# The last FFN's input quantised by VectorE alone, for every pair of rows

## The chip, the cores and the metric

The kernel runs on one core of a Trainium2 chip. The metric is the device time of one execution in microseconds; the time of a kernel is the median of several runs. The profile of one further execution on the chip is what this document reads. Its engines are TensorE (PE for its matmuls, PEld for its weight loads), VectorE (DVE), ScalarE (ACT), GpSimd (POOL) and SyncE (SP), which issues most DMAs.

## What the kernel computes

Two layers of a gated cross-attention model over `x` (32 rows of 128 tokens, 128 features) and a context of the same shape. The change lies in the last line, in the quantising of the FFN's input:

```python
def fp4_quant_dequant(x):                       # blocks of 16 along the last dimension
    scale = max(max(abs(xb)) / 6.0, 1e-12)
    idx = searchsorted(_MID, abs(xb / scale))   # the nearest of 0, 0.5, 1, 1.5, 2, 3, 4, 6
    return _GRID[idx] * sign(xb) * scale

def fp4_linear(x, w):
    return einsum('bsk,nk->bsn', fp4_quant_dequant(x), fp4_quant_dequant(w))

def _L1_ffn_ref(x, w_gate, w_up, w_down):       # 128 -> 352 -> 128
    h = silu(fp4_linear(x, w_gate)) * fp4_linear(x, w_up)
    return fp4_linear(h, w_down)

x = x + tanh(g_xattn[0]) * _L0_xattn_ref(layernorm(x), ctx)     # 8 experts, the 2 best by ctx
x = x + tanh(g_ffn[0])   * _L0_ffn_ref(layernorm(x))            # 4 experts, gated by the 2 best
x = x + tanh(g_xattn[1]) * _L1_xattn_ref(layernorm(x), ctx, ctx)  # attention, 16 heads
x = x + tanh(g_ffn[1])   * _L1_ffn_ref(layernorm(x))
```

## The kernel before

In its first third the kernel sets up, routes rows to the eight experts of the first layer and runs their tiles; in the setup VectorE alone quantises the weights of the last FFN, piece by piece (L994 to L1003). From there to the end the other three layers run interleaved: in groups of four rows (eight groups) the gated experts, row by row the attention in four steps of four heads (a "quad"), and by pairs of rows the last FFN. There are 17 units of the last FFN: pairs 0 to 14, and rows 30 and 31 each by itself (units 15 and 16, `NUNIT - 2` and up).

Every engine executes one fixed list of steps. The list comes from a table of due times per engine (`PE_AT`, `ACT_AT`, `DVE_AT`, `POOL_AT`, `SP_AT`, with tables of their own for the tail), sorted by time; engines meet by semaphores alone. So a step that is late holds up all that stands behind it on its engine, and a step never overtakes another.

A unit's steps of the last FFN are, in their order: `f_ln` (statistics, VectorE, then GpSimd L710 and L712), `f_x0` (VectorE: normalising, block maxima, scale, reciprocal, its correction L1061), `f_x1` (GpSimd: product with the reciprocal, L642), `f_x2` (VectorE: the rounding step from the exponent, L1065 and L1066), `f_x3` (GpSimd: add L646, subtract L648, product with the scale L650), `f_xt` (TensorE transposes the quantised tile, L1485, and ScalarE copies it, L868), `f_g` and `f_u` (gate and up matmuls, L1489; ScalarE's tanh, L872), `f_gu` (VectorE, L1215 and L1221), `f_h0` to `f_h3` (the same quantising for the gated tile, with the same division between the engines), `f_ht`, `f_dn`, `store`. In units 15 and 16 VectorE does the whole quantising (L1049 to L1059).

In VectorE's order, `f_x2` of an odd pair stands behind `mask` and `combine`, that of pairs 0, 2, ... 10 behind `mask`, `combine` and `logits`; right behind `f_x2` come `max` (the score minimum `nmax`, L1168), `gated` (L1112) and `swiglu` (L1116). In ScalarE's order the exponentials of that quad (L854, four, each with an accumulator read) stand ahead of `cbc` (L820) and of the copy of `f_xt` (L868); in TensorE's order `f_xt` is followed by the transposes of the probabilities of that quad (`pt`, L1461), and these by the gate matmuls. In GpSimd's order, pairs 0, 2, ... 12 have an addition to `acc` (L675) behind `f_x3`, which waits for VectorE's product `part` (L1126). The links `link(...)` on VectorE are waits for the instruction before.

Of the kernel before, what the change touches and what calls it, by code (L numbers as in the profile page):

```python
# [7 lines left out]
int32 = mybir.dt.int32  # L8
uint32 = mybir.dt.uint32
ALU = mybir.AluOpType  # L10
# [10 lines left out]
NUNIT = len(UNITS)  # L21
# [20 lines left out]
C_ROUND = 1.5 * 2.0 ** 22  # L42
# [113 lines left out]
def flamingo_kernel(nc, x, ctx, mask, g_xattn, g_ffn, Wg, bg, W1, b1, W2, b2, rw, rb, w1, w3, w2,  # L156
                    Wq, bq, Wk, bk, Wv, bv, Wo, bo, w_gate, w_up, w_down, out):
    ex = ExitStack()
    with ex:
        def sb(name, shape, dt=fp32):  # L160
            return ex.enter_context(nc.sbuf_tensor(name, shape, dt))
# [4 lines left out]
        def sem(name):  # L166
            return ex.enter_context(nc.semaphore(name))
# [100 lines left out]
        bn2, mv2, ve2, rstd2 = sb("bn2", [P, 2, 6]), sb("mv2", [P, 2, 2]), sb("ve2", [P, 2]), sb("rstd2", [P, 2])  # L268
# [8 lines left out]
        def quantising(kind, t):  # L277


            rows, n = t.shape[0], t.shape[1]  # L280
            nb = n // BLK
            v, m, amax, scale, rcp = (a[0:rows, 0:w] for a, w in zip(room[kind], (n, n, nb, nb, nb)))
            tb, vb = (a.rearrange("p (b k) -> p b k", k=BLK) for a in (t, v))
            return tb, vb, v, m, amax, scale, rcp, *(a.unsqueeze(2).broadcast_to([rows, nb, BLK]) for a in (scale, rcp))

        def x_rows(u):

            b, n = UNITS[u]
            return xnf[:, b % 2:b % 2 + n, :].rearrange("p j d -> p (j d)")
# [6 lines left out]
        def gated_row(b):  # L296
# [67 lines left out]
        stats2, ve2_made, rstd2_done = sem("stats2"), sem("ve2_made"), sem("rstd2_done")  # L364
        sg_made, hh_made = sem("sg_made"), sem("hh_made")
        scales_made, products_made, steps_made, pool_rounding, quantised = (
            {k: sem(f"{n}_{k}") for k in ("x", "h")} for n in ("scales_made", "products_made", "steps_made", "pool_rounding", "quantised"))
# [32 lines left out]
        def m_bank(step):  # L400

            k, earlier = held[step]
            return banks[k], m_emptied[k], earlier

        def m_given_back(step):

            _, emptied, earlier = m_bank(step)
            return emptied, earlier + 1
# [167 lines left out]
        def _(pool):  # L576
# [58 lines left out]
            def quantise(kind, part, t, n):  # L635

                tb, vb, v, m, _, _, _, scale, rcp = quantising(kind, t)
                if n >= NUNIT - 2:
                    return
                if part == 1:  # L640
                    pool.wait_ge(scales_made[kind], n + 1)
                    nc.gpsimd.tensor_tensor(vb, tb, rcp, ALU.mult).then_inc(products_made[kind], 1)  # L642
                else:

                    pool.wait_ge(steps_made[kind], n + 1)
                    nc.gpsimd.tensor_tensor(v, v, m, ALU.add).then_inc(pool_rounding[kind], 1)  # L646
                    pool.wait_ge(pool_rounding[kind], 2 * n + 1)
                    nc.gpsimd.tensor_tensor(v, v, m, ALU.subtract).then_inc(pool_rounding[kind], 1)  # L648
                    pool.wait_ge(pool_rounding[kind], 2 * n + 2)
                    nc.gpsimd.tensor_tensor(tb, vb, scale, ALU.mult).then_inc(quantised[kind], 1)  # L650

            for what, i in pool_order:
                if what == "gather":
# [5 lines left out]
                    for c in range(K0):  # L659
                        for j in range(TG):  # L660
                            if c == 1:
# [3 lines left out]
                                                         compute_op=ALU.add).then_inc(gathered[j // 2], 16)  # L665
                elif what in ("f_x1", "f_x3"):
                    quantise("x", int(what[3]), x_rows(i), i)
                elif what in ("f_h1", "f_h3"):
                    quantise("h", int(what[3]), h_rows(i), i)
                elif what == "acc" and i % E1 in (1, 2):  # L670

# [35 lines left out]
                elif what == "f_ln":  # L707
                    pool.wait_ge(stats2, i + 1)
                    n = UNITS[i][1]
# [171 lines left out]
        def _(dve):  # L881
            steps = [0]

            def link(ins):

                steps[0] += 1
                ins.then_inc(dve_step, 1)
                dve.wait_ge(dve_step, steps[0])
# [103 lines left out]
            for n, piece in enumerate(mlp_pieces):  # L992
                tb, vb, v, m, amax, scale, rcp, scale_bc, rcp_bc = quantising("h", piece)
                link(nc.vector.tensor_reduce(amax, tb, AX.X, ALU.max, apply_absolute_value=True))  # L994
                link(nc.vector.tensor_scalar(scale, amax, 1.0 / 6.0, 1e-12, ALU.mult, ALU.max))
                link(nc.vector.reciprocal(rcp, scale))
                link(nc.vector.tensor_scalar(rcp, rcp, NUDGE, None, ALU.mult))
                link(nc.vector.tensor_tensor(vb, tb, rcp_bc, ALU.mult))
                link(nc.vector.tensor_single_scalar(m.bitcast(int32), v.bitcast(int32), 0x7F800000, ALU.bitwise_and))
                link(nc.vector.tensor_scalar(m, m, C_ROUND, C_ROUND, ALU.mult, ALU.max))  # L1000
                link(nc.vector.tensor_tensor(v, v, m, ALU.add))
                link(nc.vector.tensor_tensor(v, v, m, ALU.subtract))
                nc.vector.tensor_tensor(tb, vb, scale_bc, ALU.mult).then_inc(mlp_quantised, 1)  # L1003
# [30 lines left out]
            for k, v in enumerate(kst):  # L1034
                if k == 1:
                    dve.wait_ge(yT_made, NTILE)
                nc.vector.memset(v.bitcast(fp32), 0.0).then_inc(kst_zeroed, 1)

            def quantise(kind, part, t, n):

                tb, vb, v, m, amax, scale, rcp, scale_bc, rcp_bc = quantising(kind, t)
                if part == 0:
                    link(nc.vector.tensor_reduce(amax, tb, AX.X, ALU.max, apply_absolute_value=True))
                    if n > 0:
                        dve.wait_ge(quantised[kind], n)
                    link(nc.vector.tensor_scalar(scale, amax, 1.0 / 6.0, 1e-12, ALU.mult, ALU.max))
                    link(nc.vector.reciprocal(rcp, scale))
                    if n >= NUNIT - 2:
                        link(nc.vector.tensor_scalar(rcp, rcp, NUDGE, None, ALU.mult))  # L1049
                        link(nc.vector.tensor_tensor(vb, tb, rcp_bc, ALU.mult))  # L1050
                        link(nc.vector.tensor_single_scalar(m.bitcast(int32), v.bitcast(int32), 0x7F800000, ALU.bitwise_and))
                        link(nc.vector.tensor_scalar(m, m, C_ROUND, C_ROUND, ALU.mult, ALU.max))
                        link(nc.vector.tensor_tensor(v, v, m, ALU.add))
                        link(nc.vector.tensor_tensor(v, v, m, ALU.subtract))
                        if kind == "h":
                            nc.vector.tensor_tensor(tb, vb, scale_bc, ALU.mult).then_inc(quantised[kind], 1)
                        else:
                            dve.wait_ge(rstd2_done, n + 1)
                            nc.vector.scalar_tensor_tensor(tb, vb, rstd2[:, 0:1], scale_bc, ALU.mult, ALU.mult).then_inc(quantised[kind], 1)  # L1059
                    else:  # L1060
                        nc.vector.tensor_scalar(rcp, rcp, NUDGE, None, ALU.mult).then_inc(scales_made[kind], 1)  # L1061
                elif n < NUNIT - 2:

                    dve.wait_ge(products_made[kind], n + 1)
                    link(nc.vector.tensor_single_scalar(m.bitcast(int32), v.bitcast(int32), 0x7F800000, ALU.bitwise_and))  # L1065
                    nc.vector.tensor_scalar(m, m, C_ROUND, C_ROUND, ALU.mult, ALU.max).then_inc(steps_made[kind], 1)  # L1066

            for what, i in dve_order:
# [17 lines left out]
                elif what == "xnT":  # L1086
                    dve.wait_ge(xnhi_done, i + 1)
                    bank, emptied, _ = m_bank(step)
# [97 lines left out]
                elif what == "f_ln":  # L1186
                    b, n = UNITS[i]
# [7 lines left out]
                elif what == "f_x0":  # L1195
                    if i >= 1:
                        dve.wait_ge(m_full, m_at["f_xt", i - 1] + 1)
                    b, n = UNITS[i]
                    if n == 2:
                        dve.wait_ge(rstd2_done, i + 1)  # L1200
                    else:
                        dve.wait_ge(stats2, i + 1)
                        link(nc.vector.tensor_scalar(xnf[:, b % 2, :], xatt[:, b % TG, :], mv2[:, 0, 0:1], None, ALU.subtract))
                        quantise("x", 0, x_rows(i), i)
                        continue
                    for j in range(n):
                        ins = nc.vector.tensor_scalar(xnf[:, b % 2 + j, :], xatt[:, b % TG + j, :], mv2[:, j, 0:1], rstd2[:, j:j + 1], ALU.subtract, ALU.mult)
                    link(ins)
                    quantise("x", 0, x_rows(i), i)
                elif what == "f_x2":  # L1210
                    quantise("x", 2, x_rows(i), i)
# [16 lines left out]
                elif what == "f_dn":  # L1228
                    b, n = UNITS[i]
                    v = xatt[:, b % TG:b % TG + n, :]  # L1230
# [297 lines left out]
```

## Time and profile before

| | us |
|---|---|
| median of 3 runs (lowest, highest) | 1065.35 (1064.79, 1068.67) |
| the profiled execution: time | 1066.4 |
| its span, first to last instruction | 1064.7 |
| TensorE matmuls busy | 889.6 |
| VectorE busy | 715.0 |
| ScalarE busy | 553.5 |
| GpSimd busy | 446.7 |

The mean granted TensorE clock of the profiled execution was 0.937 of full speed. Busy times are shares of one span and overlap; an engine is idle where it waits. Rows of a timeline begin with the start in us from the span's start and the duration; "x4" are four like instructions merged; brackets give the idle time of the engine just before, and what ended it.

### The profile page before, as it was taken

The page shows a single profiled execution, that of the slowest core. Times are in us where ns is not written, and L with a number is a line of the kernel's source. Part 1 is how long each engine was busy: PE and PEld are TensorE (multiplying, and loading weights), DVE is VectorE, ACT ScalarE, POOL GpSimd, SP SyncE. Part 2 cuts the span into 40 slices and gives each one's busy share as a digit, 9 for nine tenths or more (in the row PEclk, how much of TensorE's full clock was granted, in tenths as well). Part 3 has the DMA queues.
Part 4 walks back from the last instruction along what each step waited for, and adds up shares of the span by engine and source line. Part 5 has one row for each costly group of instructions (what it writes and reads, how often), then busy time and mean ns, then how long its engine had stood idle before and what let it go on. Part 6 is the DMA issues. An engine that isn't in the chain of part 4 may idle for free.

```text
span 1064.7 us, 16595 instructions
## 1 busy us (share of the span) xinstructions
PE 889.6 (84%) x4819; PEld 612.1 (57%) x4819; DVE 715.0 (67%) x1774; ACT 553.5 (52%) x1742; POOL 446.7 (42%) x505
## 2 busy tenths in 40 slices
PE   7341099999739899999989989989998998998887
PEld 7230078888525556556656655656665665665555
DVE  4624467666626757867967877776896786766675
ACT  2632067656402246556556556655655654664761
POOL 1477733333371341553463372354346422233132
PEclk9976589999859999999999999999999998999998
DMA  9999758776340010121130111012113010110200
GB/s 248 270 357 363 248 200 292 255 245 241 115 55 7 14 27 18 23 43 21 19 48 13 31 33 29 18 26 42 21 17 48 14 31 10 21 25 9 36 12 11
DMA packets 150462, 94.64 MB, mean 89 GB/s; under 512 B 79866, under 2 KB 134372, under 8 KB 146404
## 3 DMA queue, kind: packets, MB, share of 16 engines
q1 hardware_dynamic: 139108, 84.91, 27.5%
q0 software_dynamic: 11264, 8.66, 4.5%
q8 instruction: 40, 0.66, 0.3%
q14 instruction: 50, 0.41, 0.1%
HBM read 59.83 MB, written 33.70 MB: 88 GB/s over the span
## 4 chain that ended last, share of the span: by engine, by line
PE 57%; DVE 13%; POOL 13%; issue 7%; DMA 4%; ACT 3%; SPq 2%; DVEq 0%; ACTq 0%; POOLq 0%
PE Y L1411 8%; POOL xs_dram L615 6%; PE U L1238 6%; PE U L1239 6%; PE U L1242 6%; PE M L1461 4%; PE M L1489 3%; PE OA L1473 2%; PE M L1502 2%; DMA xs_dram<-xr 2%; POOL xin L663 2%; PE M L1456 2%; PE M L1450 2%; DVE nxn L1148 2%; PE U L1248 1%
## 5 line engine op out<-in xcount | busy, mean ns | idle before, releaser
L854 ACT ACTIVATE pr<-M,nmax 128x128 f32<-128x128 f32 x512 | 180.5, 372 | 32.4 <-DVE nmax L1168 31.7
L859 ACT ACTIVATE pT<-M 128x512 f32<-128x512 f32 x121 | 72.5, 599 | 138.7 <-PE M L1461 137.7
L1411 PE MATMUL Y<-h,w_f 128*128 128x512 f32 x256 | 138.1, 626 | 0.0
L1112 DVE SCALAR_TENSOR_TENSOR h<-h,U 128x512 f32<-128x512 f32 x128 | 87.7, 685 | 72.1 <-ACT h L825 72.0
L1238 PE MATMUL U<-xn_hi,w_hi 128*128 128x512 f32 x256 | 118.2, 462 | 3.0 <-DVE h L1116 2.1
L663 POOL DMA_INDIRECT xin<-ys_dram,slot x64 | 99.8, 1560 | 24.5 <-issue 18.2
L854 ACT ACTIVATION_READ_ACCUMULATOR pr<-M,nmax 128x1 f32 x512 | 108.4, 212 | 0.0
L825 ACT ACTIVATE h<-U 128x512 f32<-128x512 f32 x128 | 76.5, 597 | 51.2 <-PE U L1242 42.8
L1239 PE MATMUL U<-xn_hi,w_lo 128*128 128x512 f32 x256 | 101.8, 398 | 0.0
L1242 PE MATMUL U<-xn_lo,w_hi 128*128 128x512 f32 x256 | 101.8, 398 | 0.0
L1168 DVE TENSOR_REDUCE nmax<-M 128x4 f32<-128x512 f32 x128 | 87.1, 680 | 18.2 <-PE M L1456 16.8
L633 POOL TENSOR_SCALAR h_hi<-h 128x512 fp32r<-128x512 f32 x92 | 57.9, 629 | 92.5 <-ACT h L801 92.5
L1020 DVE TENSOR_TENSOR h_lo<-h,h_hi 128x512 fp32r<-128x512 f32 x92 | 63.5, 690 | 47.2 <-POOL h_hi L633 46.2
L801 ACT ACTIVATE h<-U,bt 128x512 f32<-128x512 f32 x92 | 63.4, 689 | 54.2 <-PE U L1242 53.8
L1116 DVE TENSOR_TENSOR h<-U,h 128x512 f32<-128x512 f32 x128 | 88.0, 688 | 4.9 <-DVE q_lo L1152 1.9
L1461 PE MATMUL M<-ident,pr 128*128 128x128 f32 x484 | 74.3, 276 | 7.7 <-ACT pr L854 4.6
L615 POOL DMA_INDIRECT xs_dram<-xall,slot x64 | 64.4, 1006 | 30.0 <-issue 19.2
L1461 PEld LDWEIGHTS M<-ident,pr 128*128 128x128 f32 x484 | 57.2, 141 | 28.5 <-ACT pr L854 7.5
L1450 PE MATMUL M<-mneg,ident_r 128*128 128x512 f32 x128 | 71.7, 560 | 0.0
L642 POOL TENSOR_TENSOR h_v<-hh,h_rcp 128x704 f32<-128x704 f32 x15 | 20.8, 1387 | 118.0 <-DVE h_rcp L1061 118.0
L1238 PEld LDWEIGHTS U<-xn_hi,w_hi 128*128 128x128 f32 x256 | 48.8, 191 | 22.3 <-DVE h L1116 8.0
L1473 PE MATMUL OA<-pT,vst 128*32 128x128 f32 x1024 | 54.7, 286 | 4.0 <-ACT pT L859 2.0
(387 smaller groups left out, 1999.0 us busy)
## 6 DMA issues: line engine op xcount, KB each, us to landing
wt<-w_dram SPq DMA_DIRECT2D x23, 1024.0 KB, 4.8
w_dram<-wt SPq DMA_DIRECT2D x8, 1024.0 KB, 8.5
xs_dram<-xr SPq DMA_DIRECT2D x1, 6256.0 KB, 24.7
xs<-xs_dram SPq DMA_DIRECT2D x23, 272.0 KB, 4.4
ys_dram<-acc SPq DMA_DIRECT2D x12, 256.0 KB, 2.1
key_stack<-k_dram SPq DMA_DIRECT2D x192, 16.0 KB
wt<-k_dram SPq DMA_DIRECT2D x192, 16.0 KB
ys_dram<-part SPq DMA_DIRECT2D x11, 256.0 KB, 2.0
```

Source lines behind the costliest of these rows:

```text
L615: nc.gpsimd.indirect_dma_start(xs_dram, bass.IndirectOffsetOnAxis(ap=slot[:, c, b:b + 1], axis=0), xall[:, b, :], None).then_inc(scattered ...
L663: nc.gpsimd.indirect_dma_start(xin[i % 2][:, j, :], None, ys_dram, bass.IndirectOffsetOnAxis(ap=slot[:, c, i * TG + j:i * TG + j + 1], axi ...
L854: done = nc.scalar.activation(pr[i % 2][:, c], bank[:, c], ACT.Exp, bias=nmax[i % 4][:, r:r + 1], scale=-1.0, accum_out=rsum[b % 2][:, HB ...
L1112: nc.vector.scalar_tensor_tensor(h32[i % 3][:, :], h32[i % 3][:, :], 1.0, U[0][:, :], ALU.add, ALU.mult).then_inc(gated_done, 1)
L1116: nc.vector.tensor_tensor(h32[i % 3][:, :], U[1][:, :], h32[i % 3][:, :], ALU.mult).then_inc(swiglu_done, 1)
L1168: nc.vector.tensor_reduce(nmax[i % 4][:, :], bank[:, :].rearrange("p (r n) -> p r n", r=HB), AX.X, ALU.min).then_inc(nmax_done, 1)
L1238: nc.tensor.matmul(dst, w_hi, x_hi, start=start, stop=False)
L1239: nc.tensor.matmul(dst, w_lo, x_hi, start=False, stop=False)
L1242: return nc.tensor.matmul(dst, w_hi, x_lo, start=False, stop=stop)
L1411: nc.tensor.matmul(Y[:, :], w2_f[:, e, cs], h32[i % 3][:, :], start=(c == 0), stop=(c == FC - 1)).then_inc(down_done, 1)
L1450: nc.tensor.matmul(bank[:, :], ident_r[:, :], mneg[b % 2][:, :].unsqueeze(1).broadcast_to([P, HB, S]), start=True, stop=False)
L1461: ins = nc.tensor.transpose(bank[:, c], pr[i % 2][:, c], ident[:, :])
```

## The change

A new function `on_vector(kind, u)` says which units VectorE quantises alone: the FFN's input (`"x"`) in every unit, the gated tile (`"h"`) in the last two. GpSimd's `quantise` returns for these. On VectorE the six instructions from the product with the reciprocal to the product with the scale move to a function `rounded`. For the last two units they are called at part 0 (`f_x0`), as they were; for `"x"` in pairs 0 to 14 they are called at part 2 (`f_x2`), in the place of the two instructions that stood there. The reciprocal's correction (L1061) is then a linked instruction in all units of `"x"`. The tables of due times are not changed.

```diff
--- before.py
+++ after.py
@@ -283,6 +283,10 @@
             tb, vb = (a.rearrange("p (b k) -> p b k", k=BLK) for a in (t, v))
             return tb, vb, v, m, amax, scale, rcp, *(a.unsqueeze(2).broadcast_to([rows, nb, BLK]) for a in (scale, rcp))
 
+        def on_vector(kind, u):
+
+            return kind == "x" or u >= NUNIT - 2
+
         def x_rows(u):
 
             b, n = UNITS[u]
@@ -635,7 +639,7 @@
             def quantise(kind, part, t, n):
 
                 tb, vb, v, m, _, _, _, scale, rcp = quantising(kind, t)
-                if n >= NUNIT - 2:
+                if on_vector(kind, n):
                     return
                 if part == 1:
                     pool.wait_ge(scales_made[kind], n + 1)
@@ -1036,6 +1040,20 @@
                     dve.wait_ge(yT_made, NTILE)
                 nc.vector.memset(v.bitcast(fp32), 0.0).then_inc(kst_zeroed, 1)
 
+            def rounded(kind, t, n):
+
+                tb, vb, v, m, _, _, _, scale_bc, rcp_bc = quantising(kind, t)
+                link(nc.vector.tensor_tensor(vb, tb, rcp_bc, ALU.mult))
+                link(nc.vector.tensor_single_scalar(m.bitcast(int32), v.bitcast(int32), 0x7F800000, ALU.bitwise_and))
+                link(nc.vector.tensor_scalar(m, m, C_ROUND, C_ROUND, ALU.mult, ALU.max))
+                link(nc.vector.tensor_tensor(v, v, m, ALU.add))
+                link(nc.vector.tensor_tensor(v, v, m, ALU.subtract))
+                if kind == "h" or n < NUNIT - 2:
+                    nc.vector.tensor_tensor(tb, vb, scale_bc, ALU.mult).then_inc(quantised[kind], 1)
+                else:
+                    dve.wait_ge(rstd2_done, n + 1)
+                    nc.vector.scalar_tensor_tensor(tb, vb, rstd2[:, 0:1], scale_bc, ALU.mult, ALU.mult).then_inc(quantised[kind], 1)
+
             def quantise(kind, part, t, n):
 
                 tb, vb, v, m, amax, scale, rcp, scale_bc, rcp_bc = quantising(kind, t)
@@ -1045,21 +1063,16 @@
                         dve.wait_ge(quantised[kind], n)
                     link(nc.vector.tensor_scalar(scale, amax, 1.0 / 6.0, 1e-12, ALU.mult, ALU.max))
                     link(nc.vector.reciprocal(rcp, scale))
-                    if n >= NUNIT - 2:
+                    if on_vector(kind, n):
                         link(nc.vector.tensor_scalar(rcp, rcp, NUDGE, None, ALU.mult))
-                        link(nc.vector.tensor_tensor(vb, tb, rcp_bc, ALU.mult))
-                        link(nc.vector.tensor_single_scalar(m.bitcast(int32), v.bitcast(int32), 0x7F800000, ALU.bitwise_and))
-                        link(nc.vector.tensor_scalar(m, m, C_ROUND, C_ROUND, ALU.mult, ALU.max))
-                        link(nc.vector.tensor_tensor(v, v, m, ALU.add))
-                        link(nc.vector.tensor_tensor(v, v, m, ALU.subtract))
-                        if kind == "h":
-                            nc.vector.tensor_tensor(tb, vb, scale_bc, ALU.mult).then_inc(quantised[kind], 1)
-                        else:
-                            dve.wait_ge(rstd2_done, n + 1)
-                            nc.vector.scalar_tensor_tensor(tb, vb, rstd2[:, 0:1], scale_bc, ALU.mult, ALU.mult).then_inc(quantised[kind], 1)
+                        if n >= NUNIT - 2:
+                            rounded(kind, t, n)
                     else:
                         nc.vector.tensor_scalar(rcp, rcp, NUDGE, None, ALU.mult).then_inc(scales_made[kind], 1)
-                elif n < NUNIT - 2:
+                elif on_vector(kind, n):
+                    if n < NUNIT - 2:
+                        rounded(kind, t, n)
+                else:
 
                     dve.wait_ge(products_made[kind], n + 1)
                     link(nc.vector.tensor_single_scalar(m.bitcast(int32), v.bitcast(int32), 0x7F800000, ALU.bitwise_and))
```

## Rows read from the trace of the kernel before

**Rows 1.** The page: busy time of each engine; shares of the chain that ended last.
```profile
PE 889.6 (84%) x4819; PEld 612.1 (57%) x4819; DVE 715.0 (67%) x1774; ACT 553.5 (52%) x1742; POOL 446.7 (42%) x505
...
PE 57%; DVE 13%; POOL 13%; issue 7%; DMA 4%; ACT 3%; SPq 2%; DVEq 0%; ACTq 0%; POOLq 0%
```

**Rows 2.** Stretches: length, then busy PE, PEld, DVE, ACT, POOL; clock, DMA, GB/s.
```profile
473.10:512.40 39.30, 38.15 (x234) 25.07 (x233) 30.73 (x79) 24.37 (x92) 12.34 (x13) 1.00 0.12 21
...
689.00:738.00 49.00, 44.55 (x245) 28.91 (x243) 37.27 (x89) 27.72 (x98) 27.48 (x27) 0.97 0.21 33
```

**Rows 3.** Groups of GpSimd's instructions: count | busy us, mean ns | idle before.
```profile
L646 POOL TENSOR_TENSOR x_v<-x_v,x_m 128x256 f32<-128x256 f32 x15 | 10.9, 727 | 22.4 <-DVE x_m L1066 22.4
...
L650 POOL TENSOR_TENSOR late<-x_v,x_scale 128x256 f32<-128x256 f32 x15 | 9.3, 621 | 1.2
```

**Rows 4.** Waits of TensorE from 425 to 1000 us: total, times, longest.
```profile
PE M L1432 <- DVE nxn L1148: 12.0, 6, 2.0
...
PE M L1485 <- POOL late L650: 2.6, 6, 0.4
```

**Rows 5.** Timeline of VectorE around pair 5.
```profile
648.19 0.18 DVE L1061 TENSOR_SCALAR x_rcp<-x_rcp 128x16 f32<-128x16 f32 x1
...
649.67 0.28 DVE L1065 TENSOR_SCALAR x_m<-x_v 128x256 int32<-128x256 int32 x1
...
650.19 0.68 DVE L1168 TENSOR_REDUCE nmax<-M 128x4 f32<-128x512 f32 x1
...
655.06 0.52 DVE L1215 SCALAR_TENSOR_TENSOR late<-late,M 128x352 f32<-128x352 f32 x1 [2.03 <-ACT late L872]
```

**Rows 6.** Timeline of ScalarE and TensorE around pair 5.
```profile
650.91 0.37 ACT L854 ACTIVATE pr<-M,nmax 128x128 f32<-128x128 f32 x1 [1.23 <-DVE nmax L1168]
...
652.29 0.61 ACT L820 ACTIVATE cbc<-M 128x512 f32<-128x512 f32 x1
...
652.73 0.41 PE L1485 MATMUL M<-ident,late 128*128 128x128 f32 x2 [0.42 <-POOL late L650]
...
653.17 0.38 ACT L868 ACTIVATE late<-M 128x256 f32<-128x256 f32 x1 [0.28 <-PE M L1485]
...
653.70 0.83 PE L1489 MATMUL M<-wgT,late 128*128 128x352 f32 x2
```

**Rows 7.** Timeline of VectorE in the setup: first of six, and the instruction after.
```profile
102.31 0.42 DVE L998 TENSOR_TENSOR h_v<-nxT,h_rcp 128x256 f32<-128x256 f32 x1
...
104.70 0.28 DVE L994 TENSOR_REDUCE h_amax<-nxT 96x8 f32<-96x128 f32 x1
```

**Rows 8.** Timelines of VectorE, GpSimd and ScalarE around pair 6.
```profile
687.75 0.68 DVE L1126 TENSOR_TENSOR part<-Y,cbc 128x512 f32<-128x512 f32 x1
...
689.56 0.68 DVE L1168 TENSOR_REDUCE nmax<-M 128x4 f32<-128x512 f32 x1
...
691.91 1.27 POOL L675 TENSOR_TENSOR acc<-acc,part 128x512 f32<-128x512 f32 x1
...
692.54 0.38 ACT L868 ACTIVATE late<-M 128x256 f32<-128x256 f32 x1 [0.17 <-PE M L1485]
```

**Rows 9.** Timelines of GpSimd and VectorE: an addition on each at once.
```profile
704.22 1.71 POOL L646 TENSOR_TENSOR h_v<-h_v,h_m 128x704 f32<-128x704 f32 x1 [2.01 <-DVE h_m L1066]
...
704.91 1.56 DVE L1131 TENSOR_TENSOR acc<-acc,part 128x512 f32<-128x512 f32 x1
```

**Rows 10.** Timeline of ScalarE: `cbc` in pairs 10 and 12.
```profile
867.52 0.60 ACT L820 ACTIVATE cbc<-M 128x512 f32<-128x512 f32 x1 [0.56 <-PE M L1390]
...
955.84 0.60 ACT L820 ACTIVATE cbc<-M 128x512 f32<-128x512 f32 x1 [0.51 <-PE M L1390]
```

**Rows 11.** Timelines of VectorE, ScalarE and TensorE behind `f_x2` of pair 14.
```profile
1021.47 0.68 DVE L1168 TENSOR_REDUCE nmax<-M 128x4 f32<-128x512 f32 x1
...
1022.69 0.39 ACT L854 ACTIVATE pr<-M,nmax 128x128 f32<-128x128 f32 x1
...
1025.01 0.60 PE L1461 MATMUL M<-ident,pr 128*128 128x128 f32 x4
```

## The prediction

> **What bounds the kernel now.** I read the page first: TensorE is busy for 84% of the span and VectorE for 67%, and the chain that ended last is mostly TensorE's own time [rows 1]. The reader is to see that TensorE's queue sets the time. The change touches only the part from 420 us on, where attention, the gated expert layer and the last FFN are interleaved, so next I cut that part into stretches, each from the start of one pair's `f_x2` to the next. There are 15 whole pairs, 0 to 14. In a stretch that begins with an odd pair TensorE is busy for 38.15 of 39.30 us; in one that begins with an even pair, which holds a group boundary, for 44.55 of 49.00 [rows 2]. So a microsecond for which TensorE is made to wait there is paid almost in full: it has nothing else to do, because every engine runs a fixed order.
>
> Third, the groups of instructions: GpSimd's share of this quantising is four instructions for each of 15 pairs, two kinds of about 0.73 us and two of about 0.62 us, of which one of each stands in the rows [rows 3]; together some 40 us. It is the busy time of an engine that is 42% busy. Who waits for it? In the table of waits TensorE waited for the quantised tile 2.6 us in all, in 6 pairs of 15 [rows 4]. That is all that the path shows of GpSimd's part.
>
> Last, the timeline around one odd and one even pair, engine by engine. Odd pair 5: VectorE starts its two instructions of `f_x2` at 649.67 and 0.52 later, at 650.19, the score minimum `nmax` [rows 5]. ScalarE has been waiting 1.23 us for that `nmax` and starts the exponentials at 650.91; then `cbc` at 652.29; then it waits 0.28 for the transposed tile and copies it at 653.17; TensorE's gate matmuls (L1489) follow at 653.70 [rows 6]. TensorE's order is transpose of the tile, transpose of the probabilities, gate matmuls: the second waits for the exponentials and the third for ScalarE's copy, which stands behind them. So `nmax` at the end of `f_x2`, not the quantised tile alone, sets when TensorE goes on.
>
> **The change, part by part.** Removed: the 40 us of GpSimd and its two hand-overs. Added to VectorE for each of pairs 0 to 14: the product with the reciprocal, the add, the subtract and the product with the scale, all at `f_x2`. The setup runs the same six instructions on 128x256 on VectorE alone: the first starts at 102.31, and the instruction behind the sixth at 104.70, so six take 2.39 us [rows 7]. Today the two of `f_x2` take 0.52 [rows 5]. Added: 2.39 - 0.52 = 1.87 us. One more piece: the reciprocal's correction (648.19, 0.18 us) becomes a linked instruction, so what stands behind it can no longer start 0.1 us before its end [rows 5]; I take 0.11 for that, between nothing and 0.2 (a link costs about the gaps of 0.04 in such chains, plus the lost overlap). Behind the slot `nmax` is 1.98 us later. The quantised tile itself comes slightly earlier, about 0.11 + 2.47 = 2.6 us after the present start of the slot, against the 2.9 at which TensorE's transpose shows it [rows 5, 6].
>
> Odd pairs: exponentials 1.98 later, `cbc` 1.98 later, the copy later by 1.98 less the 0.28 that it waits today, so 1.70; the gate matmuls, the next activations and all behind them 1.70 later. VectorE itself has an idle stretch of 2.03 us behind it [rows 5], so its own queue is whole again before `f_gu`; what is lost is TensorE's and ScalarE's. Six odd pairs (1 to 11): 10.2 us.
>
> Even pairs 0, 2, 4, 6, 8: GpSimd's addition to `acc` (1.27 us) stands today behind the quantising [rows 8]. With that gone it starts as soon as VectorE's `part` is made, at 688.43, so it runs about until 689.9 with the 0.11, across the new slot's start. What does an addition on VectorE cost while GpSimd runs one? VectorE's L1131 took 1.56 us from 704.91; GpSimd's L646 ran until 705.93 [rows 9], and VectorE's ended 0.54 later, as if nothing had been done before. The Trainium skill, SBUF — State Buffer, section "SBUF: two separate sides", calls the port pair that the two engines share an exclusive lock, taken also by a VectorE instruction with two SBUF inputs; by that rule, too, the new product waits for the whole addition, and these rows agree. Without any collision the extra is nothing, with it 0.75; I take 0.75, because the row is of the same kind of pair. So `nmax` is 2.73 later, and after the 0.17 that the copy waits today [rows 8] the gate matmuls are 2.55 later. Five pairs: 12.8 us (9.0 without the collision).
>
> Pairs 10 and 12: TensorE was itself late there, and ScalarE waited 0.56 and 0.51 for it at `cbc` [rows 10]. That slack comes off: 2.73 - 0.56 = 2.1 (pair 10, with a collision) and 1.98 - 0.51 = 1.5 (pair 12). Pairs 13 and 14, in the tail: `nmax` starts at 1021.47 and its exponentials only at 1022.69, since ScalarE is still busy, and TensorE's transpose behind them at 1025.01 [rows 11]. With `nmax` 1.98 later the exponentials start at about 1024.15, last the 1.5 us that they last, and the transpose comes at 1025.7: 0.7 later, 1.4 for both.
>
> Nothing is queued on SP or POOL past these steps that a transfer hangs on: the gathers stand ahead of `f_ln`, and the gated tile's quantising waits for VectorE's `h_rcp`, which moves with the rest. Sum of the waits: 10.2 + 12.8 + 2.1 + 1.5 + 1.4 = 28.0 us.
>
> The granted clock comes on top. TensorE now stands still some 2 us at each pair. A stall of that size exists once per even stretch, 2.0 us for the normalised tile [rows 4], and that stretch shows a mean granted clock of 0.97 [rows 2], some time at 1.2 instead of 2.4 GHz; 3% of 49 us is 1.5 us. The odd stretch, which has no such stall, shows 1.00. For the 12 new stalls of pairs 0 to 11 the bounds are none and all of them, 0 and 18 us; a new stall is split in two by the transposes, so I take three, 4.5 us.
>
> The profiled execution took 1066.4 us, of which the span is 1064.7; 1066.4 + 28.0 + 4.5 = 1098.9. The median of the runs is 1.05 lower, so 1098.
>
> **The rivals.** *The clock falls nearly everywhere.* The sum is then 28 + 18 = 46: 1111 us. For it: the present stall of 2.0 us. Against it: the new waits are split. Chance 0.15. *Absorbed.* VectorE's idle 2.03 us in the odd pairs swallows the added 1.98, and the exponentials turn out not to hold TensorE. Only the quantised tile's time would then matter, and the time stays within half a per cent, 1063 to 1070. Against it stands the wait of 1.23 us that ends with `nmax` [rows 6]. Chance 0.05. *Faster.* One mechanism: the tile arrives 0.3 us earlier and the 2.6 us that TensorE waits for it vanish [rows 4]; 1063 us. To be faster by more than half a per cent it would need 5 us, so GpSimd's freed port would have to give back more than 2.7 us of other blocked VectorE work. It decides only if the exponentials have over 2 us of slack, and the rows show none. The Trainium skill's GPSIMD Engine Reference, section "Engine selection", sends elementwise work on two inputs to VectorE, which it has at about twice the speed; here the setup's six steps take 2.39 us, and the present path 2.9, so the rule holds in direction, and by it the change gains. [...] Chance 0.03. *Part of it is recovered*, say half, at stalls that shrink in exchange: 1080 us, 0.12. The forecast has the remaining 0.65.
>
> **How the numbers follow.** Half a per cent, 5 us, is about what a measurement of this kernel can tell from no change. The forecast's own span is 1085 (no collision, no clock loss: 1065 + 23.5, less a few) to 1106. The range reaches to the half that is recovered and to the clock rival, 1079 to 1112; it leaves out the absorbed and the faster case and the far end of the clock. Slower: 0.65 + 0.15 + 0.12 = 0.92; same 0.05; faster 0.03.
>
> **What would show it.** After, VectorE's new six at `f_x2` take 2.4 us in odd pairs, and the first product about 1.2 in even ones, with GpSimd's `acc` addition beside it; TensorE waits for the exponentials (L1461) some 1.5 us per pair, where the wait for L650 was; an odd stretch has 41.0 us instead of 39.3, an even one about 51.5. GpSimd's busy time falls by 40 us, VectorE's grows by 26 to 32. I am wrong if the exponentials' wait on `nmax` does not grow by nearly 2 us, if stretches stay at their length, or if stalls elsewhere shrink as the new ones appear.

## The result: 4.4% slower

The changed kernel took 1114.22 us (median of 4 runs, 1109.69 to 1117.66), the kernel before, measured beside it, 1067.01 (4 runs, 1064.79 to 1070.59): a ratio of 1.0437, with a 95% interval of 1.0403 to 1.0472. The forecast was 1098 with a range up to 1112. The direction was right, and the waits nearly so; the time lies above the range. The profiled execution of after took 1110.94 us, its span is 1108.9, which is 44.2 more than before's 1064.7.

First the page of the changed kernel: busy time of each engine, and the shares of the chain that ended last. They answer to [rows 1].

```profile
PE 906.8 (82%) x4819; PEld 622.0 (56%) x4819; DVE 739.5 (67%) x1834; ACT 552.7 (50%) x1742; POOL 406.8 (37%) x445
...
PE 52%; DVE 20%; POOL 12%; issue 8%; ACT 7%; DMA 1%; DVEq 0%; SPq 0%; ACTq 0%; POOLq 0%
```

The work moved nearly as forecast: GpSimd has 39.9 us less in 60 instructions, VectorE 24.5 more in 60, where 26 to 32 were forecast. But TensorE, with the same 4819 matmuls, is busy 17.2 us longer. That points to a slower clock, and is the first hint. In the chain VectorE went from 13% to 20%.

Next the stretches from pair 5's `f_x2` to pair 6's and from there to pair 7's, with the columns of [rows 2].

```profile
668.94:710.93 41.99, 39.15 (x240) 25.46 (x242) 33.16 (x84) 24.95 (x92) 10.89 (x10) 1.00 0.12 20
710.93:764.51 53.58, 46.69 (x241) 30.16 (x239) 37.97 (x92) 27.02 (x96) 23.65 (x23) 0.90 0.19 30
```

The odd stretch has 41.99 us where 41.0 was forecast, with the clock still at 1.00; the even one 53.58 where 51.5 was forecast, and its clock is at 0.90 where it was 0.97. The larger miss is in the even stretch, in that column. Of the odd one's extra microsecond 0.7 is GpSimd's addition, which holds VectorE up ahead of the even pair's `f_x2`: with the addition held back (below) the same stretch has 41.31 us.

Now TensorE's waits from 425 to 1010 us, as in [rows 4] (total, times, longest).

```profile
PE M L1474 <- ACT cbc L824: 27.5, 13, 2.1
PE M L1445 <- DVE nxn L1161: 12.0, 6, 2.0
...
PE M L1498 <- DVE late L1052: 1.6, 5, 0.3
```

The first is new: the transposes of the probabilities (L1474, L1461 before) in all 13 pairs 0 to 12. The wait for the quantised tile fell from 2.6 to 1.6 us, and the boundary wait is as it was. The timelines of pair 5 show how the new one comes about, first VectorE's, to be held beside [rows 5].

```profile
667.39 0.17 DVE L1067 TENSOR_SCALAR x_rcp<-x_rcp 128x16 f32<-128x16 f32 x1
...
668.94 0.41 DVE L1046 TENSOR_TENSOR x_v<-late,x_rcp 128x256 f32<-128x256 f32 x1
...
670.96 0.42 DVE L1052 TENSOR_TENSOR late<-x_v,x_scale 128x256 f32<-128x256 f32 x1
671.30 0.68 DVE L1181 TENSOR_REDUCE nmax<-M 128x4 f32<-128x512 f32 x1
...
675.86 0.52 DVE L1228 SCALAR_TENSOR_TENSOR late<-late,M 128x352 f32<-128x352 f32 x1 [1.95 <-ACT late L876]
```

Then ScalarE's and TensorE's, beside [rows 6].

```profile
672.02 0.37 ACT L858 ACTIVATE pr<-M,nmax 128x128 f32<-128x128 f32 x1 [3.12 <-DVE nmax L1181]
...
673.41 0.61 ACT L824 ACTIVATE cbc<-M 128x512 f32<-128x512 f32 x1
673.89 0.40 ACT L872 ACTIVATE late<-M 128x256 f32<-128x256 f32 x1
...
671.53 0.41 PE L1498 MATMUL M<-ident,late 128*128 128x128 f32 x2
674.07 0.66 PE L1474 MATMUL M<-ident,pr 128*128 128x128 f32 x4 [2.13 <-ACT cbc L824]
674.56 0.76 PE L1502 MATMUL M<-wgT,late 128*128 128x352 f32 x2
```

The six instructions start at 668.94 and `nmax` at 671.30, 2.36 us later, against 0.52 before. ScalarE's idle time ahead of the exponentials is 3.12 us, against 1.23. TensorE's transpose of the tile (671.53) comes right behind the scores, without a wait, and then TensorE stands still for 2.13 us in one piece. What it waits for at the end is `cbc`, which ends at 674.02: the transposes write into the bank that `cbc` is read from. VectorE's own idle time behind it, 1.95 us, is about as before (2.03).

### The profile page after: what moved, and what is told of

Read it like the earlier page. It is cut to its first block, busy times and chain, and to the rows that moved or that the text cites. A ratio compares the mean times of both kernels' runs of the same rounds, so it can differ in the third digit from the quotient of the medians.

```text
span 1108.9 us, 16595 instructions
## 1 busy us (share of the span) xinstructions
PE 906.8 (82%) x4819; PEld 622.0 (56%) x4819; DVE 739.5 (67%) x1834; ACT 552.7 (50%) x1742; POOL 406.8 (37%) x445
## 4 chain that ended last, share of the span: by engine, by line
PE 52%; DVE 20%; POOL 12%; issue 8%; ACT 7%; DMA 1%; DVEq 0%; SPq 0%; ACTq 0%; POOLq 0%
PE Y L1424 6%; POOL xs_dram L619 6%; PE U L1251 5%; PE U L1255 5%; PE U L1252 5%; PE M L1474 4%; PE M L1502 3%; PE M L1515 2%; ACT pr L858 2%; POOL xin L667 2%; DVE nmax L1181 2%; PE OA L1486 2%; PE M L1469 2%; DVE nxn L1161 1%; ACT h L829 1%
## 5 line engine op out<-in xcount | busy, mean ns | idle before, releaser
L1251 PE MATMUL U<-xn_hi,w_hi 128*128 128x512 f32 x256 | 121.8, 476 | 3.5 <-DVE h L1129 2.1
L667 POOL DMA_INDIRECT xin<-ys_dram,slot x64 | 99.9, 1561 | 24.5 <-issue 18.2
L1474 PE MATMUL M<-ident,pr 128*128 128x128 f32 x484 | 76.4, 282 | 35.6 <-ACT cbc L824 27.5
L1474 PEld LDWEIGHTS M<-ident,pr 128*128 128x128 f32 x484 | 59.1, 145 | 58.9 <-ACT cbc L824 30.6
```

Of the source, the lines that this page charges most:

```text
L667: nc.gpsimd.indirect_dma_start(xin[i % 2][:, j, :], None, ys_dram, bass.IndirectOffsetOnAxis(ap=slot[:, c, i * TG + j:i * TG + j + 1], axi ...
L1251: nc.tensor.matmul(dst, w_hi, x_hi, start=start, stop=False)
L1474: ins = nc.tensor.transpose(bank[:, c], pr[i % 2][:, c], ident[:, :])
```

## The experiments

In the texts below "the place" is the way from the start of the last score matmul ahead of `f_xt` to the gate matmuls, pair by pair; each kernel's is compared with that of the kernel before, and the table has the sum over pairs 0 to 12. "At 1.2 GHz" is the sum of the trace's clock records at half speed from 400 us to the end of the span. The kernel before has 30.7 us of them, the changed one 64.9. (The 31.7 us in an expectation below count 1.1 us behind the last instruction.) "Group boundaries" are the six places where TensorE waits for the normalised rows.

| kernel | median us | ratio to before (95%) | waits at the place, pairs 0 to 12, us over before | us at 1.2 GHz |
|---|---|---|---|---|
| changed | 1114.22 | 1.0437 (1.0403 to 1.0472) | 25.2 | 64.9 |
| wait filled | 1098.05 | 1.0302 (1.0242 to 1.0362) | 25.0 | 31.4 |
| wait and boundaries filled | 1085.68 | 1.0186 (1.0133 to 1.0239) | 24.3 | 17.1 |
| odd pairs alone | 1083.21 | 1.0161 (1.0108 to 1.0215) | 10.0 | 44.4 |
| the six behind the maximum | 1076.66 | 1.0101 (1.0075 to 1.0127) | 5.7 | 42.3 |
| addition held back | 1104.94 | 1.0379 (1.0353 to 1.0405) | 20.0 | 69.6 |
| delay alone | 1096.09 | 1.0295 (1.0275 to 1.0315) | 19.8 | 47.8 |
| before, boundaries filled | 1054.54 | 0.9903 (0.9886 to 0.9919) | 0.0 | 10.2 |
| changed, three edits | 1058.89 | 0.9943 (0.9927 to 0.9958) | 1.4 | 10.2 |

The kernel before had a median of 1064.79 us on the chip of the first four experiments and 1065.17 on that of the last four.

**The wait filled.** Is it the wait alone that costs, or also the clock behind it? TensorE is given matmuls whose products are overwritten, to do in the time in which it would wait; the wait's end stays where it is.

```diff
@@ f_xt, ahead of its transposes
+                    if i < 13:
+                        for _ in range(8):
+                            nc.tensor.matmul(bank[:, :], ident_r[:, :], w1_hi[:, 0, :], start=True, stop=True)
```

> The changed kernel, with eight matmuls of 512 columns on TensorE ahead of the transposes of the quantised tile in pairs 0 to 12, about 1.9 us, in the time in which TensorE stands still for the copies on ScalarE. Theory A: of the 47 us that the change cost, about 24 are waits behind the later score minimum, and most of the rest is time at the lower TensorE clock that these waits bring on. Then the phases at 1.2 GHz behind the even pairs go away (five of 3.4 us) and those at the group boundaries may go back from 6.8 to 3.4 us; the time falls by 8 to 16 us, to 1098 to 1106. Rival B: the clock costs little, the rest of the 47 us is further waiting on VectorE's fuller queue. Then the time stays at 1114 or is longer.

The timeline of TensorE at pair 6: the eight matmuls (L1497) take the place of most of the wait, of which 0.79 us is left. The stretches are the same two as above.

```profile
707.38 1.98 PE L1497 MATMUL M<-w_hi,ident_r 128*128 128x512 f32 x8
709.20 0.38 PE L1501 MATMUL M<-ident,late 128*128 128x128 f32 x2
710.36 0.66 PE L1474 MATMUL M<-ident,pr 128*128 128x128 f32 x4 [0.79 <-ACT cbc L824]
```

```profile
663.26:705.23 41.97, 40.85 (x248) 26.99 (x250) 33.13 (x83) 24.89 (x92) 10.87 (x10) 1.00 0.12 20
705.23:756.08 50.85, 45.52 (x249) 29.74 (x249) 38.10 (x92) 26.97 (x96) 23.64 (x23) 0.97 0.20 32
```

The gate matmuls come as late as in the changed kernel (25.0 us in all against 25.2), and the odd stretch keeps its length, 41.97 for 41.99. The even one is 2.7 us shorter, its clock back at 0.97. In all 33.5 us fewer are spent at 1.2 GHz, half of which is 16.7; the medians differ by 16.2 us, the ratios by 1.35 points, 14.4 us of 1065. Between pairs 0 and 12 of the two traces it is 34.1 us fewer, and the way is 14.0 us shorter. So about a third of the loss is the clock, and it is apart from the waits.

**The wait and the boundaries filled.** The same, and matmuls also at the group boundaries.

```diff
@@ ahead of the next group's normalised rows, and of its queries
+                if what in ("nxT", "q") and i < NG - 1:
+                    for _ in range({"nxT": 8, "q": 3}[what]):
+                        nc.tensor.matmul(bank[:, :], ident_r[:, :], w1_hi[:, 0, :], start=True, stop=True)
```

> The same, and also eight and three such matmuls ahead of the transposes of the normalised rows and ahead of the q matmul at the group boundaries, where TensorE stands still for 2.0 and 0.8 us in both kernels. Theory A: no phase at 1.2 GHz is left between 420 and 960 us; the time is that of before plus 24 us of waits less the 7 to 9 us that the boundary phases cost already before: 1081 to 1092. Rival B: about 1114.

It took 1085.68 us. The even stretch that begins with pair 6's `f_x2`:

```profile
699.39:748.62 49.23, 46.59 (x261) 30.42 (x260) 37.93 (x93) 26.98 (x96) 23.67 (x23) 1.00 0.21 33
```

With the clock at 1.00 it has 49.23 us; that is the changed kernel's even stretch without the clock's part, so 4.35 of its 53.58 us were the clock. One fall of 3.4 us, at 789 us, is left between 420 and 960 us, where none was expected.

**The odd pairs alone.** `on_vector` is true for `"x"` only in odd pairs, and GpSimd keeps the others. (The counts that the two engines wait for follow; they are left out here.)

```diff
-            return kind == "x" or u >= NUNIT - 2
+            return kind == "x" and u % 2 == 1 or u >= NUNIT - 2
```

> Only the odd pairs (1, 3, ... 13) are quantised by VectorE alone; the even ones as before. Theory A: six waits of 1.5 to 1.7 us and less in pair 13, 10 us in all; in the changed kernel's trace no phase at 1.2 GHz begins behind an odd pair, so little comes on top: 1075 to 1081. If every such wait brought the clock down by itself, 10 us more: 1085 to 1090. If half of the cost of the whole change (47 us) lies in the odd pairs by number: 1088 to 1090.

It took 1083.21 us, slightly above. The wait is where it should be: 12.8 us in 6 pairs, and 10.0 us more at the place. What the expectation missed is the clock: 44.4 us at 1.2 GHz. Twenty microseconds that hold odd pair 5:

```profile
655.00:675.00 20.00, 17.68 (x87) 10.88 (x86) 15.02 (x33) 10.36 (x38) 2.61 (x2) 0.91 0.11 18
```

In the changed kernel the same wait at the same place left the clock at 1.00 for the whole odd stretch. Here it falls behind all six of the odd pairs' waits, and at four of the boundaries, as many as in the kernel before. The sum is 10.0 of waits and 6.8 of clock (half of 44.4 - 30.7), 16.8; the span grew by as much (1081.5 against 1064.7).

**The six behind the maximum.** One number: `f_x2` is due later on VectorE, so that `nmax` goes ahead of it.

```diff
-    "wo": 149.7, "f_ln": 173.87, "f_x0": 177.1, "f_x2": 179.55, "f_gu": 187.21, "f_h0": 191.92, "f_h2": 196.04, "f_dn": 212.4,
+    "wo": 149.7, "f_ln": 173.87, "f_x0": 177.1, "f_x2": 181.0, "f_gu": 187.21, "f_h0": 191.92, "f_h2": 196.04, "f_dn": 212.4,
```

> The changed kernel with one due time moved, that of f_x2 from 179.55 to 181.0, so that in pairs 0 to 12 VectorE makes the score minimum ahead of the six instructions and not behind them. Theory A: the exponentials are no longer late for the six; the quantised tile is 0.6 us later. Odd pairs cost 0.2 to 0.3 us, even ones about 1 us since the score minimum still stands behind the instruction that GpSimd's addition holds up; 1068 to 1078. Rival D: what costs is VectorE's added 26 us of work, wherever it stands in its queue: 1095 or more.

Timelines of VectorE and TensorE at pair 5:

```profile
653.81 0.68 DVE L1181 TENSOR_REDUCE nmax<-M 128x4 f32<-128x512 f32 x1
654.41 0.41 DVE L1046 TENSOR_TENSOR x_v<-late,x_rcp 128x256 f32<-128x256 f32 x1
...
657.00 0.41 PE L1498 MATMUL M<-ident,late 128*128 128x128 f32 x2 [0.50 <-DVE late L1052]
657.25 0.60 PE L1474 MATMUL M<-ident,pr 128*128 128x128 f32 x4
```

The wait for `cbc` is gone; TensorE waits 0.50 us for the tile, against 0.42 before. It took 1076.66 us: with all of the moved work still on VectorE, its place in the order wins back 3.4 of the 4.4 points of the ratio. The odd pairs are 0.08 us later at the place than in the kernel before, and pairs 0 to 8 are 0.9.

**The addition held back.** GpSimd begins the `x` part of its step `f_x3`, behind which the addition to `acc` stands, only once VectorE has quantised.

```diff
@@ GpSimd, quantise, for a unit that VectorE does
+                    if part == 3 and n < NUNIT - 2:
+                        pool.wait_ge(quantised[kind], n + 1)
```

> The changed kernel, with one wait added on GpSimd: it begins its x addition for ScalarE's copy of the gated tile only after VectorE has quantised the x rows of that pair, as it did before when it quantised them itself. Theory A (in even pairs the addition of 1.29 us holds VectorE's ops up by about 0.8 us on top of the 1.5 us of the six added ops): the wait at the place of pairs 0 to 8 falls from +2.37 to +1.5 or +1.7 us each, -3.5 to -4.5 us in all, and the time is 1104 to 1111 us; the weights' product behind f_x2 is no longer stretched. Rival (the overlap costs nothing, the even pairs' 2.4 us come from the order alone): waits of even pairs stay at +2.3 to +2.5 and the time at 1112 to 1117.

In the expectation the addition is put down to ScalarE's copy of the gated tile; it is the addition of `part` to `acc`. First pair 6 of the changed kernel, on VectorE and GpSimd:

```profile
708.93 0.68 DVE L1139 TENSOR_TENSOR part<-Y,cbc 128x512 f32<-128x512 f32 x1
...
709.69 1.29 POOL L679 TENSOR_TENSOR acc<-acc,part 128x512 f32<-128x512 f32 x1 [3.78 <-DVE part L1139]
709.73 0.37 DVE L1108 MAX8 mx<-lg 128x8 f32<-128x8 f32 x4
710.14 0.87 DVE L1110 TENSOR_TENSOR gd<-mx 128x4 f32<-128x4 f32 x1
710.93 0.41 DVE L1046 TENSOR_TENSOR x_v<-late,x_rcp 128x256 f32<-128x256 f32 x1
```

Then the same place of this kernel.

```profile
706.77 0.17 DVE L1112 TENSOR_TENSOR gd<-mx 128x4 f32<-128x4 f32 x1
706.86 0.42 DVE L1048 TENSOR_TENSOR x_v<-late,x_rcp 128x256 f32<-128x256 f32 x1
...
709.38 1.27 POOL L681 TENSOR_TENSOR acc<-acc,part 128x512 f32<-128x512 f32 x1 [6.84 <-DVE late L1054]
```

In the changed kernel an instruction on 4 elements per partition takes 0.87 us and ends (711.01) just behind GpSimd's addition (710.98); without the addition beside it, 0.17. The waits of pairs 0 to 8 fell from 2.37 us to 1.66 (pair 2: 1.87), as expected, and those of pairs 10 and 12 by 0.9 and 1.0. In pair 12 of the changed kernel the addition holds up another instruction, the second of the six, which takes 0.29 us elsewhere (GpSimd and VectorE):

```profile
995.30 1.40 POOL L679 TENSOR_TENSOR acc<-acc,part 128x512 f32<-128x512 f32 x1 [3.86 <-DVE part L1139]
995.59 1.26 DVE L1047 TENSOR_SCALAR x_m<-x_v 128x256 int32<-128x256 int32 x1
```

The clock did not follow: 69.6 us at 1.2 GHz, now behind odd pairs too. The ratio, 1.0379, is 0.6 points below the changed kernel's, and the two intervals just overlap; the waits, read from the traces, decide it.

**The delay alone.** The kernel before, GpSimd's quantising untouched. Only something to do is added to VectorE ahead of `nmax`.

```diff
@@ VectorE, quantise, part 2, behind x_m
+                        for k in range(4):
+                            link(nc.vector.tensor_reduce(spare[:, k, :], w2_f[:, k, 0:2 * P].rearrange("p (b k) -> p b k", k=BLK), AX.X, ALU.max))
```

> The kernel before, in which GpSimd still quantises the x rows, with four extra reductions of VectorE (128 x 256 each) at the end of its step f_x2, ahead of the scores' maximum, into a tile that nothing reads: only VectorE's time ahead of the maximum is lengthened, by 1.5 to 1.8 us a pair. Theory A (the loss is the maximum standing later, whatever the ops are): +1.4 to +1.8 us at the place of pairs 0 to 12, some 18 to 23 us in all, and 5 to 18 us of TensorE's slower clock: 1088 to 1106 us. Rival (what costs is that the x rows leave GpSimd: f_xt waits for another engine, GpSimd's other steps move up against VectorE): 1064 to 1072 us.

VectorE and TensorE at pair 5 of this kernel:

```profile
661.52 1.77 DVE L1070 TENSOR_REDUCE spare<-w_f 128x16 f32<-128x256 f32 x4
663.33 0.69 DVE L1172 TENSOR_REDUCE nmax<-M 128x4 f32<-128x512 f32 x1
...
664.06 0.41 PE L1489 MATMUL M<-ident,late 128*128 128x128 f32 x2 [0.42 <-POOL late L651]
666.10 0.66 PE L1465 MATMUL M<-ident,pr 128*128 128x128 f32 x4 [1.64 <-ACT cbc L821]
```

The tile comes from GpSimd exactly as before, 0.42 us late. The transposes behind it still wait 1.64 us for `cbc`, and the gate matmuls of the odd pairs are 1.55 to 1.58 us late (pair 11: 1.77), where the changed kernel has 1.52 to 1.54. The time is 1096.09 us. So 31 of the 47 us come without moving any work off GpSimd, from 1.77 us of other work ahead of `nmax`. Of the other 16 us, 5.4 are longer waits at the place, all of them in the even pairs, where GpSimd's addition meets VectorE only when the work has left GpSimd; and the changed kernel has 17.1 us more at 1.2 GHz, worth some 7 to 8.5.

**The kernel before with its boundaries filled**, with the edit at the group boundaries alone.

> The kernel before, with 8 matmuls of 512 columns on TensorE ahead of the next group's normalised rows and 3 ahead of its queries, at the six group boundaries where it waits for VectorE (12.0 us in all in the trace of before); their products are not used. Theory A (half of what a wait costs TensorE is the slower clock that follows): the 1.2 GHz stretches of before behind the boundaries go (31.7 us in all behind 400 us, some 20 of them there), the time is 1056 to 1063 us. Rival (the clock at the boundary costs nothing, as other engines set the time there): 1063 to 1068 us.

It took 1054.54 us, 1% faster than the kernel before, and faster than expected. Its even stretch from pair 6:

```profile
682.06:729.49 47.43, 45.76 (x256) 29.32 (x254) 37.00 (x89) 27.92 (x98) 27.53 (x27) 1.00 0.22 34
```

It answers to the second of [rows 2]: 49.00 us with the clock at 0.97 became 47.43 at 1.00, with the same work and 11 matmuls more. At 1.2 GHz are 10.2 us for 30.7; half of the difference is 10.2, and the medians differ by 10.6. The two spans differ by 13.2 us, of which 3.5 arise ahead of pair 0 and 9.7 behind.

**The changed kernel with three edits**: the six behind the maximum, the addition held back, the boundaries filled.

> The changed kernel with three edits together: f_x2 has a later due time (181.0 for 179.55), so that the scores' maximum precedes the six added ops; GpSimd's x addition for the gated tile begins only after VectorE's quantising; and the group boundaries hold the same unused matmuls as in the kernel before with its boundaries filled. Theory A (the change costs only by the maximum's place, the held ops and the clock): odd pairs wait +0.1, even pairs +0.1 to +0.9, and the time is 1056 to 1066 us, within 5 us of the kernel before with its boundaries filled. Rival (VectorE's added 25 us of work count wherever they are put): 1072 to 1080 us.

Its even stretch, and TensorE's wait for the quantised tile:

```profile
684.94:732.45 47.51, 45.48 (x261) 29.00 (x260) 38.04 (x92) 27.31 (x97) 24.78 (x23) 1.00 0.22 34
```

```profile
PE M L1503 <- DVE late L1054: 4.0, 11, 0.5
```

It took 1058.89 us: 55 us less than the changed kernel with the same work moved, of which the fill at the boundaries is worth 10.6 in the kernel before. But it stays 4.4 us behind the kernel before with the same fill (0.9943 against 0.9903, and the intervals lie apart). Of the 5.6 us between the two spans, 1.0 arises ahead of pair 0, 2.4 from pair 0 to 12, and 2.2 behind it. Even placed so, the move gains nothing.

## Why the prediction missed

**The removed work.** GpSimd was forecast to have 40 us less and has 39.9. That nobody waits for it but for 2.6 us was right: about the same delay with GpSimd's part untouched costs 31 of the 47 us. But its leaving is not free, as it lets the addition run beside VectorE.

**The waits.** The chain was right: the six ahead of `nmax`, `nmax` ahead of the exponentials, and these ahead of `cbc` and the copy. One link was named too early: the transposes wait not only for the exponentials but for `cbc` behind them. It changes no term, as the copy stands behind both. In odd pairs 1.70 was forecast and 1.53 came: the slot grew by 1.84 (2.36 - 0.52) rather than 1.98, and the linked reciprocal, for which 0.11 was taken, costs nothing that can be seen. Even pairs 0 to 8: 2.55 forecast, 2.37 measured. The 0.75 for the collision is confirmed in size (0.71 went when the addition was held back), but it did not stretch the first product: with GpSimd's addition starting at 709.69, the instruction ahead of it, `gd`, was caught, and the product took 0.41 us. The Trainium skill, SBUF — State Buffer, section "SBUF: two separate sides", lets the side that starts first hold the shared ports for its whole instruction; this trace agrees, with 0.87 us for an instruction that otherwise takes 0.17. Pair 10: 2.1 forecast, 1.93 measured; pair 12: 1.5 forecast, without a collision, and 2.17 measured, with one. The 2.9 us at which the prediction sees the transpose of the tile are 3.06 by its rows (652.73 - 649.67); no term rests on it. The tail's pairs show no wait at the place, and the stretch from pair 13 to 14 is 1.4 us longer. Together some 26.6 us, where 28.0 were forecast.

**The step that failed is the clock term:** "a new stall is split in two by the transposes, so I take three, 4.5 us". The trace shows 34.1 us more at 1.2 GHz. At half of it that is 17.1 us, and TensorE's busy time grew by 17.2; filling the wait gave 14 to 16 back. 26.6 + 17.1 = 43.7, and the span grew by 44.2. The sum is a little too good: between pairs 0 and 12 the filled wait prices the slow time at 0.4 rather than 0.5, and then some 3 us of the growth there lie in neither term. The prediction had the upper bound, 18 us, in hand, and the rival in which the clock falls nearly everywhere, at 1111 us, with a chance of 0.15. The rival's sum came near the result, but its picture, a fall at each new wait, holds in part only: behind the odd pairs nothing fell. The Trainium skill, TensorE: Matmul & The Clock Gate, section "HAM oscillation — how this bites in real kernels", counts such time as half lost; the filled wait comes near it, with 33.5 us at 1.2 GHz against 14.4 to 16.2 of time, and 34.1 against 14.0 between pairs 0 and 12.

Where was the argument wrong? The stall isn't split. The prediction itself has the tile come slightly earlier, so that its transposes need not wait; then they follow the scores at once (671.53) and the whole wait stands behind them in one piece, 2.13 us, as long as the boundary's 2.0. Where the clock then fell in the changed kernel, the windows at pair 6 show:

```profile
711.00:716.00 5.00, 2.61 (x18) 1.27 (x10) 4.76 (x19) 1.99 (x11) 0.00 (x0) 1.00 0.07 19
716.00:721.00 5.00, 4.94 (x15) 3.35 (x16) 2.19 (x7) 2.18 (x7) 1.10 (x5) 0.66 0.37 52
721.00:740.00 19.00, 16.88 (x103) 10.81 (x101) 17.11 (x37) 11.12 (x45) 9.44 (x8) 1.00 0.05 14
740.00:750.00 10.00, 8.81 (x39) 6.55 (x40) 3.57 (x7) 3.10 (x9) 8.47 (x6) 0.66 0.28 34
```

In the first TensorE stands still for nearly half the time; in the second it works without a break, at a mean of 0.66, partly at 1.2 GHz; the last is the group boundary, where it is at 0.66 too. The kernel before had the fall at the boundary alone, mostly a shorter one, and not in each even stretch. The changed one has both from pair 2 to pair 10.

Up to pair 12 that makes 17.1 us at 1.2 GHz behind five of the new waits, and 41.0 us at the six boundaries, where the kernel before has 17.1, though TensorE's waits at the boundaries are 12.0 us in both. So much of the added slow time lies behind old waits, for which the prediction added nothing; with the new waits filled the first figure is nothing and the second 23.9, so the new ones brought on the first and most of the growth of the second. Behind the odd ones nothing fell, so 12 waits at one and the same price was the wrong picture as well.

Nor did a split stall keep the clock up. In the kernel with the delay alone, pair 5's stall is split, 0.42 us for the tile and 1.64 for `cbc` (above). Behind it the clock falls all the same, as it does behind three more odd pairs there. From 668 to 672 us, in the columns of [rows 2], it is at 0.60:

```profile
668.00:672.00 4.00, 4.00 (x18) 2.65 (x16) 2.26 (x4) 2.00 (x10) 0.00 (x0) 0.60 0.41 51
```

**The range.** It ended at 1112, because the far end of the clock was left out. The ratio 1.0437 on the 1065.35 us that were shown is 1111.9; the kernel before has a median 1.7 us higher in the comparison, as a fourth run of 1070.59 joined the three shown. A range that reached to both bounds, 1066.4 + 28.0 + 18 with the spread of the runs on top, would have held it.

**What stays open.** Why the clock falls behind an even pair's wait and not behind an odd one's of the same 2.13 us, and behind the odd ones when only they have it (44.4 us at 1.2 GHz), or when the even ones' is 0.7 us shorter (69.6); and why the falls at the boundaries last longer with the new waits between them. The experiments show that it does, not what decides it.

## What to carry to other kernels

Look first at what stands behind the new work on the engine that gets it: some 1.8 us ahead of the one instruction that ScalarE, and through it TensorE, waits for cost 47 us, and the same work behind it 12. Where a change makes TensorE wait about as long as it already does somewhere with a fall of the clock behind it, keep a fall at each new wait inside the range, and longer ones at the old waits too. A wait that can't be removed can be filled: matmuls whose products nobody reads made the kernel before 1% faster.

## What the runs showed of the hardware

Beside the clock's two outcomes behind one and the same wait, this had not been expected:

- An instruction on 128x4 can be held up by GpSimd's addition as a large one can. Line `gd` in the changed kernel and with the addition held back, count, then shortest, median and longest in ns:

```profile
L1110 DVE TENSOR_TENSOR gd<-mx x8: 166/867/872, 315.0 to 901.3; 128x4 f32<-128x4 f32 x8
```

```profile
L1112 DVE TENSOR_TENSOR gd<-mx x8: 164/166/628, 313.7 to 893.4; 128x4 f32<-128x4 f32 x8
```

- The four MAX8 of one input that ran beside the same addition (709.73) took 0.37 us, as they did in the kernel without it beside them. One input doesn't always spare an instruction: L1047 in pair 12 (above) has one, and took 1.26 us for 0.29.
